# Cross attention of a two-layer decoder: the output product as three fp32r passes over high and low halves instead of one fp32 product

**Profiler page.** One profiled execution on the slowest core, in us unless ns is written; L12 is line 12 of the kernel. 1 busy time (PEld: TensorE's weight loads), 2 busy tenths in 40 slices (PEclk: granted clock), 3 DMA queues, 4 the chain that ended last, 5 costly groups with the idle time before them and its releaser, 6 DMA issues. The chain is left out here.

```text
span 1171.4 us, 18366 instructions
## 1 busy us (share of the span) xinstructions
PE 1006.2 (86%) x5476; PEld 757.6 (65%) x5476; DVE 906.2 (77%) x1853; ACT 762.4 (65%) x1977; POOL 274.4 (23%) x444
## 2 busy tenths in 40 slices
PE   5899998667998368888637999999999996699997
PEld 2566665555776245555425888888888885477775
DVE  6799998777888558888895777777777767788886
ACT  4999999164444269999445766766667654344443
POOL 5300000413215210000252232222232223212210
PEclk9655555778996679999867999999999997899999
DMA  9000000000000452220000000000000000000001
GB/s 346 36 1 1 1 1 1 1 1 1 1 0 1 71 92 31 24 27 0 0 1 1 1 1 1 1 1 1 2 1 2 1 2 0 1 1 0 0 0 36
DMA packets 17983, 20.06 MB, mean 17 GB/s; under 512 B 3147, under 2 KB 17023, under 8 KB 17535
## 3 DMA queue, kind: packets, MB, share of 16 engines
q1 hardware_dynamic: 17919, 19.27, 7.4%
HBM read 15.86 MB, written 3.41 MB: 16 GB/s over the span
## 5 line engine op out<-in xcount | busy, mean ns | idle before, releaser
L558 ACT ACTIVATE banks<-banks,a_minus_max 128x512 f32<-128x512 f32 x256 | 171.1, 1276 | 4.3 <-DVE a_minus_max L446 4.3
L446 DVE TENSOR_REDUCE a_minus_max<-banks 128x2 f32<-128x1024 f32 x128 | 156.2, 1224 | 18.6 <-PE banks L470 8.0
L1630 POOL TENSOR_SCALAR e_probs<-e_probs,e_inverse 128x589 f32<-128x589 f32 x128 | 97.4, 761 | 244.7 <-DVE e_inverse L1795 244.7
L558 ACT ACTIVATION_READ_ACCUMULATOR banks<-banks,a_minus_max 128x1 f32 x256 | 152.1, 823 | 0.0
L1738 ACT ACTIVATE e_probs<-e_probs,e_minus_max 128x589 f32<-128x589 f32 x128 | 101.3, 791 | 38.4 <-DVE e_probs L1804 38.4
L1428 ACT ACTIVATE dh_probs<-banks,dh_minus_max 128x256 f32<-128x256 f32 x256 | 117.8, 477 | 5.3 <-DVE dh_minus_max L1394 4.5
L1804 DVE TENSOR_SCALAR_CACHE_REDUCE e_probs<-banks,l1b_row_shift 128x589 f32<-128x589 f32 x128 | 105.7, 826 | 10.5 <-PE banks L1638 10.1
L1814 DVE TENSOR_TENSOR e_turned_low<-banks,e_turned_high 128x512 fp32r<-128x512 f32 x128 | 87.8, 687 | 31.5 <-ACT e_turned_high L1748 31.5
L1394 DVE TENSOR_REDUCE dh_minus_max<-banks 128x1024 f32 (+1 forms) x64 | 78.1, 1222 | 38.1 <-PE banks L1320 36.5
L1748 ACT CAST e_turned_high<-banks 128x512 fp32r<-128x512 f32 x128 | 74.8, 584 | 48.9 <-PE banks L1670 48.8
L470 PE MATMUL banks<-a_k_high,a_head_high 32*128 32x512 f32 x256 | 98.4, 770 | 4.8 <-ACT banks L558 2.4
(11 more groups left out here) (362 smaller groups left out, 2707.7 us busy)
## 6 DMA issues: line engine op xcount, KB each, us to landing
k_w_f<-in_w SPq DMA_DIRECT2D x1, 3280.0 KB, 21.5
d_q_stack<-split_scratch SPq DMA_DIRECT2D x24, 128.0 KB
k_w_de<-in_w SPq DMA_DIRECT2D x1, 2048.0 KB, 14.2
l_w_abc<-in_w SPq DMA_DIRECT2D x1, 1736.0 KB, 8.8
split_scratch<-d_split_parts SPq DMA_DIRECT2D x4, 384.0 KB, 5.7
d_k_stack<-split_scratch SPq DMA_DIRECT2D x24, 64.0 KB
k_x<-in_x SPq DMA_DIRECT2D x4, 256.0 KB, 3.9
out<-k_x SPq DMA_DIRECT2D x4, 256.0 KB, 2.5
```

What stands on the lines that cost most here:

```text
L446: dve.tensor_reduce(minus_max[:, i, :], k.ps[:, 2 * slot:2 * slot + 2, :], AX_X, ALU.max, negate=True).then_inc(sem["max_ready"], 1)
L558: last = act.activation(k.ps[:, 2 * slot + side, :], k.ps[:, 2 * slot + side, :], ACT.Exp, bias=minus_max[:, i, side:side + 1], accum_out= ...
L1630: pool.tensor_scalar(at, at, inverse[:, s % 4:s % 4 + 1], 1.0, ALU.mult, ALU.mult).then_inc(sem["normed"], 1)
```

**Old kernel.**

- time, median of 3 runs: 1177.21 us (1176.87 to 1181.41)
- profiled execution, its own time: 1173.19 us
- its span: 1171.4 us
- busy over the span: TensorE, VectorE, ScalarE, GpSimd: 1006.2, 906.2, 762.4, 274.4 us
- outputs of the changed stage, first and last `output` matmul: 652.0 and 968.2 us from the span's start
- GpSimd in the folding stage: last operation starts at 389.03 us and takes 0.53 us; the next one, of the next stage, at 415.36 us after 25.80 us idle

**Computes.**

```python
def _L1_xattn_ref(x, latents, ...):
    xn = _layernorm(x, gamma_media, beta_media)
    ln = _layernorm(latents, gamma_lat, beta_lat)
    q = ln @ Wq + bq
    kv_input = jnp.concatenate([xn, ln], axis=1)
    kv = kv_input @ Wkv + bkv
    k, v = jnp.split(kv, 2, axis=-1)
    q, k, v = (to_heads(q), to_heads(k), to_heads(v))
    q = q * DH ** (-0.5)
    sim = jnp.einsum('bhid,bhjd->bhij', q, k)
    attn = jax.nn.softmax(sim, axis=-1)
    out = jnp.einsum('bhij,bhjd->bhid', attn, v)
    out = out.transpose(0, 2, 1, 3).reshape(b, -1, INNER)
    return out @ Wo + bo
...
x = x + _L1_xattn_ref(ctx_1024, _layernorm(x, axis=-1), ...)
```

**Patch.** The folded value and output matrices are no longer kept as fp32 in place. ScalarE still takes them out of PSUM into the same place, and GpSimd then makes a high half (a cast to fp32r) and a low half (the difference) of them, in two groups, in the folding stage. In the stage of heads ScalarE's copy of the attended values writes fp32r (`attn_high`), a new operation on VectorE, `low_attended`, subtracts that from the same PSUM bank into `attn_low`, and signals `attn_ready`; `output` is three fp32r matmuls instead of one fp32 matmul. `low_attended(u - 2)` stands on VectorE between `invert(u, 1)` and `maximum(u, 2)`.

```diff
@@ attn1_project
-        score_w = m.sb("score_w", [P, XH * D])
+        score_w, output_w = m.sb("score_w", [P, XH * D]), weight(k, "e_vT")
@@ gpsimd, for g in range(2)
                 pool.tensor_tensor(k.score_w[:, 1, at], score_w[:, at], k.score_w[:, 0, at], ALU.subtract)
+                out = k.w_vo[:, :, 4 * g:4 * g + 4, :].rearrange("p a h d -> p a (h d)")
+                pool.tensor_copy(out[:, 0, :], output_w[:, at]).then_inc(output_high, 1)
+                pool.wait_ge(output_high, g + 1)
+                pool.tensor_tensor(out[:, 1, :], output_w[:, at], out[:, 0, :], ALU.subtract)
@@ scalar
-                act.copy(k.w_vo[:, 4 * g:4 * g + 4, :],
-                         k.ps[:, 6 + g, :].rearrange("p (h d) -> p h d", h=4)).then_inc(fold_taken, 1)
+                act.copy(output_w[:, 4 * g * D:4 * (g + 1) * D], k.ps[:, 6 + g, :]).then_inc(fold_taken, 1)
@@ xattn1_heads
-        attn = m.sb("attn", [P, 2, S])
+        attn_high, attn_low = m.sb("attn_high", [P, 2, S], F32R), m.sb("attn_low", [P, 2, S], F32R)
@@ tensor, output(u)
                 pe.wait_ge(sem["attn_ready"], u + 1)
                 if h == 0 and b:
                     pe.wait_ge(sem["y_ready"], b)
-                pe.matmul(k.ps[:, OUT, :], k.w_vo[:, h, :], attn[:, u % 2, :], start=(h == 0),
+                pe.matmul(k.ps[:, OUT, :], k.w_vo[:, 0, h, :], attn_high[:, u % 2, :], start=(h == 0), stop=False)
+                pe.matmul(k.ps[:, OUT, :], k.w_vo[:, 0, h, :], attn_low[:, u % 2, :], start=False, stop=False)
+                pe.matmul(k.ps[:, OUT, :], k.w_vo[:, 1, h, :], attn_high[:, u % 2, :], start=False,
                           stop=(h == XH - 1)).then_inc(sem["out_done"], 1)
@@ scalar, take_attended(u)
-                act.copy(attn[:, u % 2, :], k.ps[:, ATTEND, :]).then_inc(sem["attn_ready"], 1)
+                act.copy(attn_high[:, u % 2, :], k.ps[:, ATTEND, :]).then_inc(sem["attn_high"], 1)
@@ vector
+            def low_attended(u):
+                dve.wait_ge(sem["attn_high"], u + 1)
+                dve.tensor_tensor(attn_low[:, u % 2, :], k.ps[:, ATTEND, :], attn_high[:, u % 2, :],
+                                  ALU.subtract).then_inc(sem["attn_ready"], 1)
...
                 if now:
                     invert(u, 1)
+                if u >= 2:
+                    low_attended(u - 2)
                 if now:
                     maximum(u, 2)
@@ decoder
-            k.w_vo = weight(k, "e_vT").rearrange("p (h d) -> p h d", h=XH)
+            k.w_vo = l.sb("w_vo", [P, 2, XH, D], F32R)
```

More of the change, by code:

```diff
@@ L1113, in attn1_project @@
         score_high, biases_high = m.sem("score_high"), m.sem("biases_high")
+        output_high = m.sem("output_high")
         block = ctx.enter_context(nc.Block())
@@ L1613, in xattn1_heads @@
         turned_low = m.sb("turned_low", [P, 2, KT, S], F32R)
-        attn = m.sb("attn", [P, 2, S])
+        attn_high, attn_low = m.sb("attn_high", [P, 2, S], F32R), m.sb("attn_low", [P, 2, S], F32R)
         names = ["q_done", "q_high", "q_low", "scored", "max_ready", "exp_done", "inv_ready", "normed", "turned",
-                 "t_high", "t_low", "attended", "attn_ready", "out_done", "y_ready"]
+                 "t_high", "t_low", "attended", "attn_high", "attn_ready", "out_done", "y_ready"]
         sem = {x: m.sem(x) for x in names}
```

**Forecast.** TensorE was taken to bound the stage of heads; 0.62 us of waiting less 0.17 us saved, 29 times, gave 13 us, with some 1 us more 14 us slower: 1191.5 us, between 1184 and 1200 us.

**After the run.** The kernel now needs 1.3% more time.

The change takes 1195.92 us (median of 6 runs) beside 1179.88 us of the kernel before (median of 6): a ratio of 1.0134 (95% interval 1.0106 to 1.0161), 16.0 us slower. The profiled execution took 1195.94 us, span 1194.1 us.

What follows compares the result with a forecast made beforehand.

Steps and rivals of the forecast that it cites:

- TensorE bounds the stage: Stage of heads: TensorE sets the pace, busy 312.76 of 313.00 us, while VectorE has 227.21 us of work.
- Three fp32r passes: Output product on TensorE: 0.69 us in place of 0.86 us, returning 0.17 us a unit, 32 times, 5.4 us.
- The late bank: PSUM bank shared with the query projection: free at about 808.01, 0.62 us after TensorE gets there, in units 3 to 31.
- The two handovers: Signals from copy to subtraction and from subtraction to projection, estimated at 0.03 and 0.08 us.
- The net 0.45 us: Stage of heads: 0.62 us of waiting less 0.17 us saved a unit, 29 times, 13 us slower.
- some 1 us: Added to the forecast's 13 us for the tail and for refilling TensorE.
- The wait comes back in each unit: Query projection: TensorE's order is fixed and the copy's chain starts from its own work that turn, so each unit waits.
- The other side: Maxima and exponentials ahead of the copy move earlier, the wait vanishes: about 1172 us; faster by over 0.5% had chance 0.07.
- VectorE's 22 us more: Low half on VectorE in the stage of heads: 0.69 us a unit, 22 us in all, fitting its free time.
- GpSimd's four operations: Added operations in the folding stage, said to fall into GpSimd's idle time and cost nothing.

**Why the prediction was right.**

The main cause of the slowdown is that TensorE waits about 0.6 us in each unit for the PSUM bank that the attended values share with the query projection, because the bank is now freed by VectorE's subtraction and no longer by ScalarE's copy. With the subtraction and its signal added alone to the kernel before, the time rose by 21 us (1197.95 beside 1177.12 us); with the bank freed by the copy, and an operation as long on VectorE at the same place (which leaves out the low half), the change took 1173.67 beside 1177.12 us. The prediction (1191.5 us, 14 us slower) had this mechanism; measured were 16.0 us (1195.92 beside 1179.88 us, 1.34% slower). Its steps:

- **TensorE bounds the stage, so its pace is what counts.** Right. It had no idle time to speak of in the stage of heads before (0.24 us of 313 us), and each wait went into the time in full: with the subtraction alone, where nothing is saved, a unit grew by 0.60 us. In the change there are 29 waits of the projection, and the stage took 14.4 us more.
- **Three fp32r passes save 0.17 us a unit.** Right: the output product held TensorE for 0.86 us before and 0.70 us after, and where the wait was taken away a unit got 0.16 us shorter (median 10.34 in place of 10.50 us). The page FP8 and Floating Point Precision of the Trainium skill, section TensorE Precision Notes, has fp32 as four passes through the array. The trace agrees in the main, if one fp32r matmul is taken as one pass: 0.86 us for fp32 is 3.7 times the 0.23 us between the starts of fp32r matmuls of the same size.
- **The late bank costs 0.62 us a unit, 29 times.** Right: copy, handover and subtraction (808.15 to 809.43) now end after the transposes that fill the time, and the projection starts 0.95 us after these in place of 0.36 us, 0.59 us of waiting. The two handovers, put at 0.03 and 0.08 us, were 0.03 us (copy to subtraction) and 0.06 us (subtraction to projection). The net 0.45 us that were forecast measured 0.45 us a unit (median 10.95 in place of 10.50 us). The stage's 14.4 us are 13.3 us of such units and 1.1 us at its end, where the last two outputs wait for the subtraction themselves (2.4 us of waits in place of 0.9 us); the forecast had 13 us and some 1 us, counting the saving of the passes 29 times and not 32 (0.5 us).
- **The wait comes back in each unit, and doesn't heal itself.** Right. The copy stands behind an exponential on ScalarE, which follows a maximum on VectorE and scores on TensorE of the same turn of the loop; when TensorE waits, this chain moves along with it. The other side, that the wait vanishes and about 1172 us remain, came only when the release was changed. It also shrank when four transposes were moved from behind the projection to ahead of it: the stage of heads was then 2.8 us longer than before, in place of 14.4 us, and the time 1183.39 beside 1177.12 us.
- **VectorE's 22 us more fit into its free time.** Right: with an operation as long on VectorE, but off the bank's release, the stage was 3.2 us shorter than before.
- **GpSimd's four operations cost nothing.** Wrong, by about 2 us. GpSimd itself had 25.8 us to spare in the folding stage, but its longer work overlaps subtractions on VectorE that read two tiles in SBUF: two of them took 1.75 and 1.51 us in place of 0.68 and 0.41 us, and the stage's chain on VectorE 17.3 us in place of 15.1 us. With the four operations alone added to the kernel before, it was 17.3 us too. The prediction looked at the idle time of the engine that got the work, and not at what the work does to its neighbour. With 14.4 us of the heads and these 2 us the sum is 16.4 us, near the measured 16.0 us. How near is in part chance: beside the 19 other runs of the kernel before (1177.12 us) the change is 18.8 us slower, and the 2 us were seen in the traces alone.

**What to carry to other kernels.**

When a low half is split from values in PSUM, the bank is held for two operations in a row instead of one: count who else waits for that bank, and compare the chain copy, subtraction, signals with the work that the waiting engine has in the meantime. A margin of 0.2 us under a saturated engine turns into a wait once 0.7 us are put into it, 29 times over, and eats a saving of 0.17 us a unit. Two remedies were measured here: an earlier release (the stage of heads 3.2 us shorter than before the change, though that kernel leaves out the low half) and work of the waiting engine moved ahead of the wait (11.6 us of the stage's 14.4 us back). A bank of its own for the attended values was not tried. Before work goes to an engine with free time, look also at what its neighbours read meanwhile: GpSimd had the time, and VectorE's chain grew by 2.2 us.

**What the runs showed of the hardware.**

GpSimd and VectorE held each other up in the folding stage: a VectorE subtraction with two SBUF inputs that starts at 390.77 us, while GpSimd's subtraction runs from 390.38 to 391.97 us, ends at 392.52 us, 0.55 us after GpSimd's and not 0.68 us after its own start. GpSimd's cast that started meanwhile (391.92 us) took 1.07 us, where the same cast took 0.61 us at 387.27 us. Between this subtraction and VectorE's next, an operation of VectorE that reads PSUM (392.45, 0.74 us) is as long as ever, though GpSimd's cast runs beside it. The page SBUF — State Buffer of the Trainium skill, section Who interferes with whom, says that a VectorE instruction with two SBUF inputs contends with a GpSimd instruction that reads SBUF, and that the later one blocks for the whole of the other. This trace agrees, with those numbers.

The wait of 0.59 us in a unit of 10.9 us didn't move the granted clock of TensorE: it is 1.00 in the stage before and after.
